# Graph layers and experts on one core: features normalized by ScalarE, and the pairs of blocks between the layers in a two-deep order

## The edit

Four edits. (1) In the counting, the two operations per pair that normalize feature rows go from VectorE to ScalarE, as an activation with scale and bias; VectorE makes the bias (minus mean times root) once, and ScalarE's three preparatory operations wait for it. (2) Between the layers, the ReLU output hT and the bank of the W7 product exist twice, and TensorE transposes pair b before it multiplies pair b-1 (it was the other way round). (3) In the last group of layer 1 the combination, its copy and its store stand before that group's pairs, and the last two pairs' loads before the stores of pairs. (4) In the first slot of layer 2 TensorE applies up to three steps of the first chunk before it sums the first group. The sizes of the count products stay at 128x150.

```diff
+        hTs = [hT, area(o_ohk, KD * PT * P).rearrange("p (k n) -> p k n", k=KD)]
+        ps_fs = [ps_f, split(bank[3][:, :], PT)]
...
@@ sync
+                    if k == TAIL - 1:
+                        store_group(0, LOOP_GROUPS + k)
                     for b in TAIL_PAIRS[k]:
...
-                    store_group(0, LOOP_GROUPS + k)
+                    if k < TAIL - 1:
+                        store_group(0, LOOP_GROUPS + k)
                 for b in range(LATE_PAIR, NPAIR):
                     load_early(b)
-                    store_table(b - 1)
-                store_table(NPAIR - 1)
+                for b in range(LATE_PAIR - 1, NPAIR):
+                    store_table(b)
@@ vector
-            def feature_norm(b):
-                dve.wait_ge(f_T, b)
-                for t in range(PT):
-                    rows = bass.ds(b * PT + t, 1)
-                    last = dve.tensor_scalar(xn_a[:, t:t + 1, :], x_all[:, rows, :], mv[:, rows, 0], rv[:, 1, rows],
-                                             ALU.subtract, ALU.mult)
-                last.then_inc(f_norm, 1)
...
-                    for i, b in enumerate(pairs):
-                        if s == NORM_SLOT[i]:
-                            feature_norm(b)
...
-                rsqrt_of(Links(dve, f_links), mv[:, :, 1])
+                y = rsqrt_of(Links(dve, f_links), mv[:, :, 1])
+                dve.scalar_tensor_tensor(out=rv[:, 0, :], in0=mv[:, :, 0], scalar=-1.0, in1=y, op0=ALU.mult,
+                                         op1=ALU.mult).then_inc(f_links, 1)
@@ scalar
+            def feature_norm(b):
+                act.wait_ge(f_T, b)
+                for t in range(PT):
+                    row = bass.ds(b * PT + t, 1)
+                    last = act.activation(xn_a[:, t, :], x_all[:, row, :].rearrange("p a n -> p (a n)"), ACT.Identity,
+                                          bias=rv[:, 0, row], scale=rv[:, 1, row])
+                last.then_inc(f_norm, 1)
...
             def tail_pair(b):
                 pair_root(b)
-                pair_relu(0, b, b6c)
+                act.wait_ge(T_mm[0], b + 1)
+                if b > 1:
+                    act.wait_ge(p_mm, b - 1)
+                for k in range(KD):
+                    last = act.activation(hTs[b % 2][:, k], ps_T[:, k], ACT.Relu, bias=b6c[:, k:k + 1])
+                last.then_inc(h_ready[0], 1)
                 if b:
-                    pair_out(b - 1)
+                    pair_out(b - 1, ps_fs[(b - 1) % 2])
...
             def scalars():
+                act.wait_ge(f_links, 3 + 4 * NEWTON + 1)
...
                     for i, b in enumerate(pairs):
+                        if s == NORM_SLOT[i]:
+                            feature_norm(b)
                         if s == XT_SLOT[i]:
                             feature_copies(b, 0)
...
+                    if k == TAIL - 1:
+                        copy_rows(0, n)
                     for b in TAIL_PAIRS[k]:
                         tail_pair(b)
-                    copy_rows(0, n)
+                    if k < TAIL - 1:
+                        copy_rows(0, n)
@@ tensor
+            def project_tail(b):
+                pe.wait_ge(h_ready[0], b + 1)
+                if b > 1:
+                    pe.wait_ge(p_out, b - 1)
+                for t in range(PT):
+                    for k in range(KD):
+                        last = pe.matmul(ps_fs[b % 2][:, t], hTs[b % 2][:, k, t * P:(t + 1) * P], w7[:, k],
+                                         start=(k == 0), stop=(k == KD - 1))
+                last.then_inc(p_mm, 1)
...
             def tail_pair(b):
+                pair_T(0, b, b % 2)
                 if b:
-                    project(b - 1, 0, w7, ps_f)
-                pair_T(0, b, b % 2)
+                    project_tail(b - 1)
...
-                if g is not None:
+                if g:
                     sums(1, g)
...
                 for step in steps[:3]:
                     apply_step(1, c, step)
+                if g == 0:
+                    sums(1, g)
...
+                    if k == TAIL - 1:
+                        combine(0, n)
                     for b in TAIL_PAIRS[k]:
                         tail_pair(b)
-                    combine(0, n)
+                    if k < TAIL - 1:
+                        combine(0, n)
```

More of the change, by code:

```diff
@@ L1647, in pair_relu, with pair_out @@
                 last.then_inc(h_ready[L], 1)
-            def pair_out(b):
+            def pair_out(b, bank=ps_f):
                 act.wait_ge(p_mm, b + 1)
@@ L1653, in pair_out @@
                     at = bass.ds(b * PT + t, 1)
-                    last = act.activation(xp[:, at, 0:D], ps_f[:, t:t + 1], ACT.Copy, scale=rs_out[:, at])
+                    last = act.activation(xp[:, at, 0:D], bank[:, t:t + 1], ACT.Copy, scale=rs_out[:, at])
                 last.then_inc(p_out, 1)
@@ L1821, in _ @@
                         load_chunks()
+                    if k == TAIL - 1:
+                        copy_rows(0, n)
                     for b in TAIL_PAIRS[k]:
                         tail_pair(b)
-                    copy_rows(0, n)
+                    if k < TAIL - 1:
+                        copy_rows(0, n)
                 for b in range(LATE_PAIR, NPAIR):
                     tail_pair(b)
-                pair_out(NPAIR - 1)
+                pair_out(NPAIR - 1, ps_fs[(NPAIR - 1) % 2])
                 layer2_slots(layer2_slot)
@@ L2171, in _ @@
                         apply_step(0, CHUNKS - 1, step)
+                    if k == TAIL - 1:
+                        combine(0, n)
                     for b in TAIL_PAIRS[k]:
                         tail_pair(b)
-                    combine(0, n)
+                    if k < TAIL - 1:
+                        combine(0, n)
                 for b in range(LATE_PAIR, NPAIR):
                     tail_pair(b)
-                project(NPAIR - 1, 0, w7, ps_f)
+                project_tail(NPAIR - 1)
                 pe.wait_ge(p_out, NPAIR)
```

## The computation

```python
deg_out = segment_sum(edge_weight, src, N); deg_in = segment_sum(edge_weight, dst, N)
norm = edge_weight * rsqrt(deg_out[src] * deg_in[dst] + 1e-12)
def layer(x, W, b):
    return relu(segment_sum((x @ W)[src] * norm[:, None], dst, N) + b)
x = x + layer(layer(layernorm(x), W6, b6), W7, b7) @ Wp + bp
xn = layernorm(layernorm(x)) * gamma + beta
w_full = scatter(softmax(top2(xn @ Wr + br)))            # 8 experts, 2 chosen
x = x + sum_e (gelu(xn @ W1[e] + b1[e]) @ W2[e] + b2[e]) * w_full[:, e]
```

## Baseline

| | us |
|---|---|
| time, median of 3 (lowest, highest) | 3730.37 (3723.2, 3738.02) |
| the profiled execution's own time | 3728.56 |
| its span | 3726.8 |
| PE / DVE / ACT / POOL busy | 2916.2 / 1891.1 / 841.7 / 2004.7 |
| counting, the first 250 us: DVE / ACT / PE busy | 241.36 / 161.25 / 137.47 |
| 1700 to 1800: PE / ACT / POOL busy | 62.66 / 32.58 / 46.68 |
| 1800 to 1850: PE / ACT / POOL busy | 23.08 / 12.14 / 6.89 |
| GpSimd's idle time between its last gather of layer 1 and its first of layer 2 (at 1840.98) | 58.94 |
| ScalarE's idle time before its first copy of layer 2 (at 1896.67) | 58.12 |

### One profiled run, no edit

How to read it: one execution, slowest core, us unless ns; L and a number is a source line. 1 busy time by engine, 2 the same in 40 slices (tenths; PEclk the granted TensorE clock), 3 DMA queues, 4 the chain that set the end, 5 groups by cost and what they waited for, 6 DMA issues and landing times. The chain is left out here.

```text
span 3726.8 us, 51276 instructions
## 1 busy us (share of the span) xinstructions
PE 2916.2 (78%) x16293; PEld 2126.8 (57%) x16293; DVE 1891.1 (51%) x5842; ACT 841.7 (23%) x1996; POOL 2004.7 (54%) x2012
## 2 busy tenths in 40 slices
PE   4564689999999999985557787888888764689995
PEld 3554356666666666663335555555555542479884
DVE  9998557666676666642100343444434435652210
ACT  5677111111111111102200000000000000245652
POOL 0000656666666566665266666666666556447663
PEclk8798799999999999997878998988888875699998
DMA  3012445555455554457445656555555564334444
GB/s 109 9 29 88 134 123 165 164 164 165 131 164 165 162 163 148 143 175 236 110 133 178 190 187 191 187 181 181 182 185 175 182 194 121 79 62 71 70 64 103
DMA packets 198552, 527.71 MB, mean 142 GB/s; under 512 B 40429, under 2 KB 128261, under 8 KB 192037
## 3 DMA queue, kind: packets, MB, share of 16 engines
q0 software_dynamic: 106176, 263.88, 28.5%
q1 hardware_dynamic: 89540, 245.64, 18.3%
q10 hardware_dynamic: 2592, 15.16, 1.0%
HBM read 380.37 MB, written 150.56 MB: 142 GB/s over the span
## 5 line engine op out<-in xcount | busy, mean ns | idle before, releaser
L868 POOL DMA_INDIRECT arena<-table,src_i x1792 | 1719.5, 960 | 1114.7 <-issue 487.5
L1909 PE MATMUL bank<-arena 128*128 128x257 f32 x4704 | 1233.4, 399 | 64.4 <-issue 52.7
L1909 PEld LDWEIGHTS bank<-arena 128*128 128x128 f32 x4704 | 928.0, 200 | 356.7 <-issue 130.9
L1902 PE MATMUL bank<-arena 128*128 128x343 f32 x1440 | 584.0, 494 | 143.5 <-DVE arena L1184 69.6
L1184 DVE TENSOR_TENSOR arena<-arena,bank 128x343 f32 x720 | 366.5, 509 | 416.2 <-PE bank L1902 197.6
L1902 PEld LDWEIGHTS bank<-arena 128*128 128x128 f32 x1440 | 266.4, 199 | 293.1 <-DVE arena L1184 147.4
L1929 PE MATMUL bank<-arena,s_all 128*32 128x257 f32 x3584 | 316.3, 416 | 30.8 <-issue 16.2
L1608 ACT COPY zs<-bank 128x257 f32<-128x257 f32 x112 | 41.9, 374 | 1195.7 <-remote 680.8
L1165 DVE TENSOR_SCALAR arena<-iota_key,arena 128x343 f32<-128x343 bf16 x720 | 291.3, 405 | 0.0
L892 POOL DMA_INDIRECT acc<-arena x105 | 176.9, 1685 | 155.6 <-ACT arena L1733 129.6
L1166 DVE TENSOR_SCALAR arena<-iota_b,arena,w_sb 128x128 f32<-128x128 bf16 x720 | 255.8, 355 | 0.0
(11 more groups left out here) (237 smaller groups left out, 2829.9 us busy)
## 6 DMA issues: line engine op xcount, KB each, us to landing
chunks<-arena SPq DMA_DIRECT2D x24, 3307.5 KB
arena<-chunks SPq DMA_DIRECT2D x22, 3307.5 KB
arena<-table,src_i POOLq DMA_INDIRECT x1792
zsum<-zc SPq DMA_DIRECT2D x112, 128.5 KB
zrow<-zsum SPq DMA_DIRECT2D x50, 257.0 KB
arena<-in_W ACTq DMA_DIRECT2D x16, 512.0 KB
arena<-chunks ACTq DMA_DIRECT2D x2, 3307.5 KB
rows_x<-arena SPq DMA_DIRECT2D x25, 264.0 KB
```

Source lines behind the costliest of these rows:

```text
L868: pool.indirect_dma_start(gat[:, r, j, :], None, table[L], bass.IndirectOffsetOnAxis(ap=src_i[:, col:col + 1], axis=0)).then_inc(gathered[ ...
L1902: pe.matmul(ps_b[t % 2], ohw[:, t % OH_RING], ohk[:, t % OH_RING], start=True, stop=True).then_inc(built, 1)
L1909: last = pe.matmul(ps_ap, adj[:, c % 2, h, 0:P], xp[:, h], start=(h == 0), stop=(h == XB_ALL - 1))
```

## On the chip

| | before | after |
|---|---|---|
| time, median of 28 runs each (lowest, highest), us | 3737.29 (3723.2, 3761.82) | 3755.78 (3731.17, 3785.08) |
| the profiled execution's own time, us | 3728.56 | 3761.05 |
| its span, us | 3726.8 | 3759.2 |
| PE / DVE / ACT / POOL busy, us | 2916.2 / 1891.1 / 841.7 / 2004.7 | 2926.0 / 1878.9 / 868.1 / 2004.0 |

A forecast was written before the change was run, and what follows sets the result against it. Bound by chains passing between engines, not one busy engine: counting +1, pairs between the layers +7, early last group -8, opening of layer 2 0, sum about 0. Forecast 3729 us, in 8 of 10 cases 3706 to 3749.

The forecast's parts named there:

- the cost per pair between the layers: Between the layers: output waits for the product, next root stands behind it; 4.5 us per pair, +7 over 23 pairs.
- The ring: Between the layers: a pair's transposes, ReLU, output and product in a ring, 4.15 us per pair before the change.
- Early end of the last group: End of layer 1: early combination and last loads remove 5.25 us of waiting and part of the next pair's, -8 us.
- Counting: Normalizing on ScalarE: +6 us in two-pair iterations, -7 in one-pair ones, +2 for ScalarE's wait for roots; +1 in all.
- Opening of layer 2: First slot of layer 2: chunk steps before the first sums hide in a wait that ScalarE's first copy outlasts, 0 us.
- The favourable rival, pairs at 3 us: Between the layers: loads run far ahead, layer 1 gathers end earlier, about 3698 us; faster by over 0.5% had 0.2.

## Looking back

### Why the prediction was wrong

The prediction was no change (3729 us, a sum of about zero). The kernel became slower by 0.47% (1.0029 to 1.0065), median 3755.78 against 3737.29 us, outside the stated range of 3706 to 3749. Of the 27 us between forecast and measurement, 7 are the kernel before itself, whose median of 28 runs lies above the 3730.37 of three runs that the forecast started from.

The main cause is TensorE's new order between the layers: it transposes pair b before it multiplies pair b-1. ScalarE's output of b-1 then waits for the product, and behind that output stand, in ScalarE's order, the root that the next pair's scaling needs, and in SyncE's order the store with the next load behind it. Pairs came every 6.19 us instead of 5.23, and the stretch from pair 1 to the first gather of layer 2 grew from 135.7 to 153.1 us. With only that order put back, in a kernel that kept every other part of the change, the ratio to the kernel before was 0.9989 (0.9969 to 1.0009). With only the second buffers and the new order added to the kernel before, it was 1.0039 (1.0018 to 1.0060).

Point by point:

- **The step that failed: the cost per pair between the layers.** The prediction named the right mechanism (output behind the product, next root behind the output, loads behind stores) and sized it at 0.35 us per pair, 4.5 against 4.15, 7 us in all (0.35 x 23 would be 8). Measured were 6.19 against 5.23 us per pair, 0.96 x 21 = 20 us. The ring itself was priced well: where the rows had landed and the clock was full, pairs came 4.31 to 4.32 us after each other in the changed kernel and 4.15 to 4.21 in the kernel before. What failed was to take every pair as such a pair. Both 4.15 and 4.5 leave out the waits for rows and the low clock, and the change made the fast pairs rarer, 3 of 21 spacings instead of 9. The product was put in at 1.96 us, its length at the full clock, but products over 2.7 us went from 5 to 12 of 25 (3.62 us at half the clock), and the granted clock of the stretch from 0.88 to 0.79. TensorE's waiting, which had been split between products (20.5 us, at most 2.2 at a time) and transposes (17.2), now stood in front of the transposes alone, 51.5 us in 23 waits. It is likely, though no run changed the clock alone, that this is why the clock fell more often, and that a slow product then lengthened the next wait by delaying the output and the root. The Trainium skill, page "TensorE: Matmul & The Clock Gate", section "HAM oscillation — how this bites in real kernels", says that waits for DMA between bursts of matmuls can make each burst start on the low clock. The trace agrees in the effect: a product whose transposes came after 4.28 us of idle time took 3.62 us at a granted clock of 0.50, and one whose transposes came after 1.70 us took 1.89 at 1.00. Here TensorE waited for rows that VectorE scales.
- **Early end of the last group: right in direction, mis-sized.** Forecast were 8 us. From pair 22's transposes to the first gather of layer 2 it went from 25.9 to 23.1 us, 2.8 less, since the last loads still stood behind two stores and the last products took 3.4, 3.0 and 2.5 us. Alone on the kernel before, this edit gave 0.9986 (0.9961 to 1.0011) and 3.4 us less from pair 22 to the first gather of layer 2.
- **Counting: right in its two opposite parts, the sum off by 4 us.** Iterations with two pairs grew from 12.84 to 13.8 us (forecast +0.7 each, +6 in all; measured +5 over the eight), because ScalarE, already nearly full, got 1.08 us per pair more and kept its 2.2 us wait. The iterations with one pair shrank from 11.3 to 10.7 us but the first of them grew by 3.4, as ScalarE waited for the roots before three preparatory operations (forecast +2): together -1.6, not -5. Another 1.2 us came behind the last iteration, where VectorE waited 4.71 us for TensorE instead of 3.46. The counting ended 4.7 us later, forecast 1. With only this part of the change the counting ended 4.8 us later, and the time was 1.0001 of before (0.9977 to 1.0025).
- **Opening of layer 2: right, nothing.** TensorE did its first chunk steps in the gap, but ScalarE's first copy of layer 2 came 56 us after the first gather in both kernels (1840.98 to 1896.67; 1860.47 to 1916.54), and GpSimd began its 65th gather 90.5 and 91.0 us after its first. No run had this edit alone. But of the four kernels that were measured beside the same runs of the kernel before, the three without this edit took 1910, 1913 and 1921 us from the first gather of layer 2 to the end, and the one with it 1916.
- **The favourable rival, pairs at 3 us.** Where rows had landed, pairs did follow each other in 2.6 us once the root and the loads no longer waited for the output. But VectorE then waited 50.6 us for rows, and the mean stayed at 5.47 us. With the product first and the second buffers kept it was 5.34. So SyncE's loads, not TensorE's ring, set the pace, and they never ran far enough ahead: in SyncE's order they stand behind stores, which waited 50.2 us for ScalarE's outputs and 14.0 for the sums of layer 1. That GpSimd's gathers of layer 1 would end earlier came out the other way, as they waited 36.5 us instead of 14.3 for the sums that free their ring. The same section of the Trainium skill reports of a matmul kernel, reordered to do all K-tiles of an M-tile before it waits for DMA, that double-buffering PSUM gave no further gain. The trace agrees in kind: 5.34 us per pair with the second buffers (and the other three edits in place), 5.23 in the kernel before.

What stays open: 12.9 us of the 32 between the two profiled executions lie in layer 2 and behind, where the diff touches only the first slot. That stretch took 1886 us in the kernel before, 1899 in the changed one, and 1888 and 1903 in the two kernels that changed only ScalarE's and SyncE's order between the layers and have the same code in layer 2 as the changed one. So I take it for variation between executions; the medians, 18.5 us apart, agree with the +4.7 and +17.4 of the changed stages less the 2.7 between them. How much of the 17.4 comes through the root, the loads and the clock each isn't separated. With the stores one pair later, which frees the loads, the spacing fell to 5.63 but the time only to 1.0031 (1.0011 to 1.0051), and with the roots ahead as well it came to 0.9995 (0.9974 to 1.0016).

### What to carry to other kernels

When two stages of a pipeline are swapped on one engine, follow what the other engines keep, in their own order, behind the stage that moved back: here a root of 0.2 us and a load stood behind an output that began to wait for a product. The second buffers paid nothing here, because in-order queues tied the two pairs together again and the loads came too late to feed them. Read the cost of an item over the whole stretch (5.23 us here) and not only where the ring runs undisturbed (4.15), and where TensorE waits in front of a product, look for rows of that product at the low clock (3.6 us against 1.9) before you price it.

### What the runs showed of the hardware that wasn't expected

- Two activations of 128x256 with both scale and bias taken per partition took ScalarE 1.08 us beside 0.73 for VectorE's two operations on the same rows: 1.5 times as long, where the forecast had put about 0.75. ScalarE's outputs from PSUM of the same size with a scale alone took 0.84.
- ScalarE sat idle for 58.1 to 58.7 us at the start of layer 2 in all eight kernels, although the stretch ahead of it differed by 26 us. Of it some 33 us came after the sums that it copies were done (in the kernel before they ended at about 1863.6, the copy started at 1896.67). The profile puts it down to "remote", and no run here shows the cause. In the changed kernel the copy started at 1916.54, after 58.48 us of idle time; in the kernel before:

```profile
1896.67 0.37 ACT L1608 COPY zs<-bank 128x257 f32<-128x257 f32 x1 [58.12 <-remote]
```
